# Second expert layer: rows gathered as normed/raw pairs, gated results added in SBUF, finished rows scattered to the output

## The edit

In the second expert layer the raw rows of `X` are stored beside the normed ones, in a table of rows of 256 values, and each of the 32 indirect DMAs gathers rows of both, in sorted order, each tile into a place of its own. The gate of each pair's rows is brought into sorted order by 32 more matmuls on one-hot tables. ScalarE, in place of VectorE, copies the turned tiles out of PSUM. VectorE multiplies a pair's result by its gate and adds it to the raw rows in SBUF, and 32 indirect DMAs scatter the finished tiles to the output. The stores to `routed_out`, the gathers by `pos` and the stores of `X` to the output are gone there, and the loops of this layer are written out. The first expert layer stays as it was.

```diff
-        r_delta = sb("r_delta", [P, NB, T])
-        r_du = sb("r_du", [P, NB, T])
-        r_xm = sb("r_xm", [P, NB, T])
-        r_zs = sb("r_zs", [P, NB, T])
+        regions = sb("regions", [P, 4, NB, T])
+        r_delta, r_du, r_xm, r_zs = (regions[:, k] for k in range(4))
...
+        flat = regions[:, :, :, :].rearrange("p a b t -> p (a b t)")
+        couples = flat[:, 2 * NB * T - (E - 1) * 2 * D:2 * NB * T + RT * 2 * D].rearrange("p (k w) -> p k w", w=2 * D)
+        final_xT = flat[:, 0:(RT + E - 1) * P].rearrange("p (k t) -> p k t", t=P)
+        final_rows = couples[:, E - 1:E - 1 + NT, :]
...
+        last_loaded = [sem(f"l_loaded{u}") for u in range(4)]
+        last_xT = sem("l_xT")
+        last_gate_hot, last_gate_ps = sem("l_gate_hot"), sem("l_gate_ps")
+        s_rows = sem("s_rows")
...
-        out_tiles = out.rearrange("b (h p) d -> p (b h) d", p=P)
+        out_rows = out.rearrange("b s d -> (b s) d")
+        both_rows = nc.dram_tensor("both_rows", (T, 2 * D), F32, kind="Internal").ap()
+        both_tiles = both_rows.rearrange("(j p) w -> p j w", p=P)
...
-            keep_normed(ffn[1])
-            routed_tiles(ffn[1])
             for g in range(NG):
                 a, b = g * GT, (g + 1) * GT
-                sp.wait_ge(ffn[1].added, g + 1)
-                sp.dma_start(out_tiles[:, a:b, :], X[:, a:b, :]).then_inc(s_out, 16)
-            sp.wait_ge(s_out, 16 * NG)
+                sp.wait_ge(d_x, g + 1)
+                sp.dma_start(both_tiles[:, a:b, D:2 * D], X[:, a:b, :]).then_inc(s_rows, 16)
+            sp.wait_ge(ffn[1].turn.xs, 1)
+            sp.dma_start(both_tiles[:, :, 0:D], XN).then_inc(kept, 16)
+            sp.wait_ge(s_out, 16 * NT)
...
-            routed(ffn[1])
+            f = ffn[1]
+            pool.wait_ge(s_rows, 16 * NG)
+            pool.wait_ge(f.source, 2)
+            pool.wait_ge(f.kept, 32)
+            for k in range(NT):
+                if k % 3 == 0 and k >= 12:
+                    pool.wait_ge(f.x_ps, k // 3 - 3)
+                pool.indirect_dma_start(out=final_rows[:, k, :], out_offset=None, in_=both_rows,
+                                        in_offset=bass.IndirectOffsetOnAxis(ap=source[:, k:k + 1],
+                                                                            axis=0)).then_inc(last_loaded[k // 3 % 4], 16)
+            for k in range(NT):
+                pool.wait_ge(f.y, min(k + E - 1, RT - 1) // 3 + 3)
+                pool.indirect_dma_start(out=out_rows,
+                                        out_offset=bass.IndirectOffsetOnAxis(ap=source[:, k:k + 1], axis=0),
+                                        in_=final_rows[:, k, D:2 * D], in_offset=None).then_inc(s_out, 16)
...
+                if f.n == 1:
+                    with act.Fori(0, RT // 3) as i:
+                        tiles(i)
+                    return
+
+                def turned_tiles(i):
+
+                    n = min(3, NT - i * 3)
+                    act.wait_ge(f.x_ps, i + 1)
+                    A(final_xT[:, i * 3 + E - 1:i * 3 + E - 1 + n, :],
+                      bank[6][:, 0:n * P].rearrange("p (s t) -> p s t", s=n), ACT.Copy).then_inc(last_xT, 1)
+
+                turned_tiles(0)
+                for i in range(RT // 3):
                     tiles(i)
+                    if i + 1 < TURNS:
+                        turned_tiles(i + 1)
...
-                ch.step(V.tensor_scalar(pair_at, tl_b, float(E), float(P), ALU.add, ALU.mult))
+                if n == 0:
+                    ch.step(V.tensor_scalar(pair_at, tl_b, float(E), float(P), ALU.add, ALU.mult))
+                else:
+                    ch.step(V.scalar_tensor_tensor(out=couple_b, in0=tile_b, scalar=float(E), in1=tl_b, op0=ALU.add,
+                                                   op1=ALU.add))
...
-                ch.step(V.tensor_tensor(pos[:, :], pos[:, :], pair_at, ALU.add))
+                if n == 0:
+                    ch.step(V.tensor_tensor(pos[:, :], pos[:, :], pair_at, ALU.add))
+                else:
+                    ch.step(V.tensor_copy(gate_part[:, 0], gate[:, :]))
...
+                if n == 1:
+                    last_layer(f, each)
+                    return
...
+            def last_layer(f, each):
+
+                ch.link(V.tensor_tensor(gate_rest, gate[:, :], gate_part[:, 0], ALU.subtract))
+                wide = (NT // R8, RT, R8)
+
+                def over_couples(v):
+                    return col(v.rearrange("p (q r) -> p q r", r=R8), 2).broadcast_to([P, *wide])
+
+                ch.step(V.tensor_copy(gate_part[:, 1], gate_rest))
+                ch.link(V.tensor_tensor(hot_couple, col(couples_k, 1).broadcast_to([P, *wide]), over_couples(couple_b),
+                                        ALU.is_equal))
+                ch.link(V.tensor_tensor(gate_part[:, 2], gate_rest, gate_part[:, 1], ALU.subtract))
+                for c in range(3):
+                    V.tensor_tensor(gate_hot[:, c], hot_couple, over_couples(gate_part[:, c]),
+                                    ALU.mult).then_inc(last_gate_hot, 1)
+
+                def behind_of(i):
+
+                    three = dve.value_load(etab[0:1, i:i + 1], min_val=0, max_val=E ** 3 - 1)
+                    return [three % E, three // E % E, three // (E * E)]
+
+                def weights(i, behind):
+
+                    if i > 0:
+                        dve.wait_ge(f.h_ps, i * 3)
+                    for s in range(3):
+                        last = V.tensor_copy(W1x[:, s:s + 1], W1s[:, bass.ds(behind[s], 1), :])
+                    last.then_inc(f.x, 1)
+
+                def added(i, behind):
+
+                    apart(dve, f.y_ps, i + 1)
+                    for s in range(3):
+                        p = i * 3 + s
+                        row = couples[:, bass.ds(behind[s] + p, 1), D:2 * D].rearrange("p a d -> p (a d)")
+                        last = V.scalar_tensor_tensor(out=row, in0=bank[LAST_Y_BANK[i % 2]][:, s * P:(s + 1) * P],
+                                                      scalar=gate_of[:, p:p + 1], in1=row, op0=ALU.mult, op1=ALU.add)
+                        if s < 2:
+                            ch.link(last)
+                    last.then_inc(f.y, 1)
+                    dve.wait_ge(f.y, i + 3)
+
+                behind = behind_of(0)
+                weights(0, behind)
+                dve.wait_ge(last_gate_ps, 1)
+                parts = bank[GATE_BANK][:, 0:3 * RT].rearrange("p (c k) -> p c k", c=3)
+                ch.link(V.tensor_copy(gate_of, parts[:, 0]))
+                for c in range(1, 3):
+                    ch.link(V.tensor_tensor(gate_of, gate_of, parts[:, c], ALU.add))
+                for i in range(RT // 3):
+                    if i + 1 < RT // 3:
+                        following = behind_of(i + 1)
+                        weights(i + 1, following)
+                    added(i, behind)
+                    behind = following
...
-            for g in range(NG):
-                gathered_group(ffn[1], g)
-                dve.sem_inc(ffn[1].added, 1)
...
+            def last_layer(f):
+
+                pe_.sem_inc(f.y, 2)
+
+                def turned_tiles(i):
+
+                    n = min(3, NT - i * 3)
+                    pe_.wait_ge(last_loaded[i % 4], i // 4 * 48 + 16 * n)
+                    if i > 0:
+                        pe_.wait_ge(last_xT, i)
+                    for s in range(n):
+                        last = tr(bank[6][:, s * P:(s + 1) * P], final_rows[:, i * 3 + s, 0:D], ident[:, :])
+                    last.then_inc(f.x_ps, 1)
+
+                turned_tiles(0)
+                for j in range(NT):
+                    q, r = j // R8, j % R8
+                    if j == 0:
+                        pe_.wait_ge(last_gate_hot, 3)
+                    last = mm(bank[GATE_BANK][:, 0:3 * RT], hot_place[:, q, :, r], gate_hot[:, :, q, :, r],
+                              start=(j == 0), stop=(j == NT - 1))
+                last.then_inc(last_gate_ps, 1)
+                for i in range(RT // 3):
+                    three = pe_.value_load(etab[0:1, i:i + 1], min_val=0, max_val=E ** 3 - 1)
+                    behind = [three % E, three // E % E, three // (E * E)]
+                    pe_.wait_ge(f.x, i + 1)
+                    pe_.wait_ge(last_xT, min(i + 1, TURNS))
+                    if i > 0:
+                        pe_.wait_ge(f.h, i * 3)
+                    for s in range(3):
+                        rows_of = final_xT[:, bass.ds(behind[s] + (i * 3 + s), 1), :].rearrange("p a t -> p (a t)")
+                        for c in range(FC):
+                            last = mm(bank[s][:, c * P:(c + 1) * P], W1x[:, s, c * P:(c + 1) * P], rows_of,
+                                      start=True, stop=True)
+                        last.then_inc(f.h_ps, 1)
+                    if i + 1 < TURNS:
+                        turned_tiles(i + 1)
+                    pe_.wait_ge(f.y, i + 1)
+                    for s in range(3):
```

(37 more changed lines are left out.)

## What the kernel has to compute

```python
x = x + _L0_attn_a_ref(_layernorm(x, axis=-1), qk, ov)
x = x + _L0_ffn_ref(_layernorm(x, axis=-1), Wg, W1, W2)
x = x + _L0_attn_b_ref(_layernorm(x, axis=-1), ...)
x = x + _L0_ffn_ref(_layernorm(x, axis=-1), Wg, W1, W2)     # the change acts here

def _L0_ffn_ref(x, Wg, W1, W2):        # T = 4096, E = 8, D = 128, F = 256, cap = 512
    probs = jax.nn.softmax(xt @ Wg, axis=-1)
    _, top_idx = jax.lax.top_k(probs.T, cap)
    ...                                # tok2exp: one expert for each token
    for e in range(E):
        gate = jnp.where(tok2exp == e, weights, 0.0)
        h = jax.nn.gelu(xt @ W1[e], approximate=False) @ W2[e]
        out = out + gate[:, None] * h
```

## The kernel as it stood

| what | value |
|---|---|
| time, median of 3 runs (lowest to highest) | 889.12 us (885.26 to 889.12) |
| the profiled execution's own time | 885.85 us |
| its span in the profile | 884.1 us |
| busy in the span: TensorE, VectorE, ScalarE, GpSimd | 651.7, 676.6, 562.1, 457.0 us |
| packets of the DMA queue that GpSimd fills | 4,096, 8.40 MB |

### One profiled run, no edit

The page is one execution under the profiler, slowest core; times in us unless marked ns, Lnnn a source line. Parts: engine busy times, 40 slices in busy tenths (PEclk is TensorE's granted clock), DMA queues, the critical chain, the costliest instruction groups (busy, mean ns, idle before and its releaser), DMA issues.

```text
span 884.1 us, 14512 instructions
## 1 busy us (share of the span) xinstructions
PE 651.7 (74%) x4539; PEld 532.8 (60%) x4540; DVE 676.6 (77%) x1628; ACT 562.1 (64%) x1197; POOL 457.0 (52%) x317
## 2 busy tenths in 40 slices
PE   3997126956989688989999998989899981169600
PEld 2787016852433487888888887878777760058500
DVE  6875783538978799999999999999987767835222
ACT  1565821333789999999999999999455538313200
POOL 4000006727300399999999999999510000067174
PEclk9999556987999699999999999999999995569955
DMA  8100032321100133333333333334400000314233
GB/s 232 15 1 1 1 95 63 104 60 50 31 1 10 37 104 108 101 109 104 107 100 108 102 102 108 99 105 129 135 1 1 1 1 1 95 48 106 65 101 83
DMA packets 62024, 62.48 MB, mean 71 GB/s; under 512 B 9415, under 2 KB 43018, under 8 KB 61962
## 3 DMA queue, kind: packets, MB, share of 16 engines
q1 hardware_dynamic: 57866, 53.30, 20.9%
q0 software_dynamic: 4096, 8.40, 3.7%
HBM read 50.01 MB, written 11.67 MB: 70 GB/s over the span
## 4 chain that ended last, share of the span: by engine, by line
PE 40%; ACT 23%; DVE 17%; POOL 8%; issue 7%; DMA 3%; DVEq 0%; POOLq 0%; SPq 0%; ACTq 0%
ACT work L867 11%; POOL r_zs L624 5%; ACT dBuT L850 4%; PE decay_ps L1638 4%; ACT wfold L850 4%; PE y_ps L1864 3%; PE y_ps L1780 3%; DVE work L1085 3%; PE y_ps L1629 3%; PE decay_ps L1761 3%; DVE work L1376 3%; PE decay_ps L1767 2%; POOL work L645 2%; PE bank L1792 1%; PE decay_ps L1852 1%
## 5 line engine op out<-in xcount | busy, mean ns | idle before, releaser
L1376 DVE TENSOR_TENSOR_SCAN work<-work,decay_ps 128x1024 f32<-128x1024 f32 x128 | 287.8, 2270 | 5.3 <-ACT work L867 2.8
L645 POOL TENSOR_TENSOR work<-work,C_bc 128x1024 f32<-128x1024 f32 x86 | 203.6, 2381 | 3.0 <-DVE work L1376 2.2
L619 POOL DMA_INDIRECT work<-normed_rows,source x64 | 61.9, 967 | 254.0 <-DVE source L1199 234.7
L867 ACT ACTIVATE work<-r_delta,Aneg 128x510 f32<-128x510 f32 x256 | 169.5, 712 | 10.0 <-DVE work L1376 9.1
L1780 PE MATMUL y_ps<-ident,work 128*128 128x128 f32 x1024 | 133.3, 273 | 2.6 <-POOL work L645 2.0
L1780 PEld LDWEIGHTS y_ps<-ident,work 128*128 128x128 f32 x1024 | 115.7, 141 | 4.5 <-POOL work L645 4.3
L645 POOL TENSOR_TENSOR work<-work,win_s 128x1024 f32<-128x1024 f32 x42 | 100.0, 2382 | 2.0 <-DVE work L1376 1.5
L624 POOL DMA_INDIRECT r_zs<-routed_out,pos x64 | 61.3, 958 | 53.2 <-DMA routed_out<-work 34.3
L850 ACT ACTIVATE wfold<-duT,B_T 128x256 f32<-128x256 f32 x176 | 76.6, 499 | 0.1
L850 ACT ACTIVATE dBuT<-duT,B_T 128x256 f32<-128x256 f32 x176 | 76.6, 498 | 0.0
L745 ACT ACTIVATE work<-y_ps 128x256 f32<-128x256 f32 x52 | 20.0, 384 | 82.0 <-PE y_ps L1629 80.5
(11 more groups left out here) (317 smaller groups left out, 1414.1 us busy)
## 6 DMA issues: line engine op xcount, KB each, us to landing
C_bc<-routed_out SPq DMA_DIRECT2D x86, 256.0 KB, 3.1
win_s<-routed_out SPq DMA_DIRECT2D x42, 256.0 KB, 3.2
routed_out<-work SPq DMA_DIRECT2D x26, 192.0 KB
r_du<-in_L_ffn_W SPq DMA_DIRECT2D x32, 128.0 KB, 3.8
normed_rows<-r_zs SPq DMA_DIRECT2D x2, 2048.0 KB, 8.7
X<-in_L_attn_a_input_data SPq DMA_DIRECT2D x4, 512.0 KB, 6.0
out<-X SPq DMA_DIRECT2D x8, 256.0 KB, 2.3
work<-normed_rows,source POOLq DMA_INDIRECT x64, 2.6
```

Of the source, the lines that this page charges most:

```text
L619: pool.indirect_dma_start(out=xin[:, i % 2, s, :], out_offset=None, in_=normed_rows, in_offset=bass.IndirectOffsetOnAxis(ap=source[:, k:k ...
L645: pool.tensor_tensor(h[:, m % 4], h[:, m % 4], col(C_bc[m % 3]).broadcast_to([P, NB, G]), ALU.mult).then_inc(c_hC, 1)
L867: last = A(o, d, ACT.Exp, scale=Aneg[:, b, n:n + 1])
L1376: V.tensor_tensor_scan(h[:, m % 4].rearrange("p b t -> p (b t)"), decay[:, m % 2].rearrange("p b t -> p (b t)"), decay_ps[:, m % 2].rearra ...
```

## A guess before measuring

Bound by GpSimd's indirect DMAs and the hole between their series: the last of 64 starts at 777.49 + 63 x 1.26 = 856.9 us; 2.6 to land and some 3.2 behind give about 863 span, 866 us device time, range 859 to 875.

## Measured

New time over old: 0.9837, so faster.

The changed kernel takes 872.0 us in the median of four runs (869.62 to 874.65). The kernel before, timed once more beside it, takes 887.69 us in the median of four (885.26 to 889.12). The ratio is 0.9837, with a 95% interval of 0.9815 to 0.9858: faster by 1.4 to 1.9%, some 15.7 us. The forecast was 866 us with a range of 859 to 875.

The account below looks back on a forecast made before the run.

Parts of the forecast that it names:

- the number of indirect DMAs stays and each costs the same: Last expert layer, GpSimd: 32 gathers and 32 scatters replace 32 and 32 gathers, at 1.26 us each.
- The way to a slower kernel: Last layer's scatters: double-size rows or scattered writes cost 2.0 us per scatter, 24 us more, giving 890 us; chance of slower 0.03.
- TensorE's and VectorE's new work stays off the path: Last layer: gate matmuls delay TensorE by some microseconds at most, unseen by scatters starting 40 us after the first gather.
- the addition and the output store behind the last gather come off the end: End of the last layer: an addition of 1.14 us and an output store of 2.3 us vanish behind the last landing.
- pause or two on the queue: GpSimd's queue of indirect DMAs: possible pauses that would make the span 864 us in place of about 863.
- the hole between the series: Last layer, GpSimd: the 17.5 us wait behind the store, before the second series of indirect DMAs, is taken away.

## Looking back

### Why the prediction held, and where its sum was off

**The main cause.** The kernel is faster because GpSimd no longer waits between its two series of 32 indirect DMAs in the last layer. Before, the second series gathered results in token order, and could begin only when the last of 13 stores of results had landed: 17.5 us of idle time. After the change a finished tile is scattered in the order in which tiles are computed, so the second series follows the first at once (0.31 us). This was shown both ways: with all scatters held until the last results are there, the changed kernel idles 19.4 us and takes 891.6 us, more than the 885.6 us of the kernel before beside it; and the kernel before with only that wait taken away (its second series gathered from a table that was there already) takes 869.7 us, 0.9822 of before, where the full change has 0.9837 (0.9815 to 0.9858).

**That the number of indirect DMAs stays and each costs the same: right.** It had been put at 1.26 us for each. Gathers of rows twice as long hold GpSimd for 0.966 us (0.964 before, both without the first few) and scatters for 0.972, each with 0.30 us of issue: 1.28 us from one scatter to the next. The way to a slower kernel, scatters at 2.0 us each, did not come about.

**That TensorE's and VectorE's new work stays off the path: right.** The 32 gate matmuls take 6.8 us in front of the first turn, and the last additions end 61.2 us after the routing list against 58.3 us for the last store before. No scatter waited for a result; the first one starts 41.3 us after the first gather, and by then the turns are far ahead of it.

**That the addition and the output store behind the last gather come off the end: wrong.** The prediction took 3.4 us off for them (1.14 and 2.3). The time from the start of the last indirect DMA to the end of the span is 9.26 us before and 9.28 us after. It is 9.26 us also in the kernel before with the additions left out, whose output stores are out long before; that kernel takes 885.1 us, 0.9995 of before (0.9978 to 1.0012). In the profiles of all five kernels run (before, after and three variants) the DRAIN instruction with which GpSimd's queue closes the program ends 8.08 us after its last indirect DMA, and the span 0.23 us later. Behind the output store SyncE still waited 2.9 us for the other engines, so removing the addition and the store gave nothing. The tail had been read from the chain of waits, which ends at the last addition, at 878.6 us, and says nothing of the 5.5 us behind it; the sum took 2.3 of them for a store on the path.

**The rest of the difference.** The prediction's sum would have made the stretch from the routing list (the list of rows that the gathers go by) to the end 21.1 us shorter, with a span of 863 in place of 884.1 us; in the profiles it is 16.0 us shorter (106.9 to 90.9). Of the 5.1 us, 3.1 are the end just named (9.2 in place of 6.1 us). The 64 indirect DMAs take 80.9 us from the first start to the last, where 79.4 were taken: 0.7 us of that are the first two gathers, which took 1.17 and 1.40 us, 0.5 the scatters and 0.3 single gathers of 1.03 us. The first gather also starts 0.75 us after the list and not 0.26. The "pause or two on the queue" for which the prediction added 1 us did not come: what looks like one in the chain of waits is the closing DRAIN, and the DMAs around it start 1.26 us apart before and 1.27 after. With the 5.1 us in place of that allowance the forecast would have been 868 us of span, or 870 us of device time, against runs of 869.62 to 874.65 us and their median of 872.0. So the mechanism that carries the forecast, the hole between the series, was right, and the range of 859 to 875 was wide enough for what the sum lacked.

**The late start in the profile is not the work of the changed layer.** The routing list is ready 4.8 us later in the profiled execution after. Some 1.6 us of that were lost by 304 us (the same scan on VectorE starts at 303.75 us after and 302.17 before); the kernel before without the additions starts it at 303.63. Most of the rest was lost in the state space block, where VectorE stood still for 3.44 us without waiting for anything that the profile shows, and TensorE and ScalarE ran dry behind it. The chain of waits there, of the kernel after:

```profile
327.88 2.03 DVE dBuT L1478
329.91 3.44 issue
333.36 0.41 DVE regions L1469
```

TensorE's granted clock fell behind this pause and not ahead of it (start:end, length, busy us and count of PE, PEld, DVE, ACT, POOL, granted clock, DMA share, GB/s). First the kernel before:

```profile
330.00:333.00 3.00, 3.00 (x30) 3.00 (x29) 3.00 (x3) 3.00 (x8) 3.00 (x2) 1.00 0.31 102
333.00:336.00 3.00, 2.67 (x23) 2.24 (x21) 3.00 (x2) 3.00 (x6) 3.00 (x2) 1.00 0.40 130
```

and the kernel after:

```profile
330.00:333.00 3.00, 0.26 (x3) 0.02 (x1) 3.00 (x1) 0.95 (x3) 3.00 (x2) 1.00 0.46 131
333.00:336.00 3.00, 2.23 (x14) 1.83 (x14) 3.00 (x4) 0.00 (x1) 0.29 (x1) 0.77 0.35 118
336.00:339.00 3.00, 2.89 (x18) 2.92 (x19) 3.00 (x3) 2.73 (x6) 2.96 (x2) 0.66 0.00 0
339.00:342.00 3.00, 3.00 (x28) 2.85 (x27) 3.00 (x3) 3.00 (x8) 3.00 (x2) 1.00 0.32 101
```

TensorE was busy for 0.26 of the 3 us up to 333 us, still at 1.00 (2.4 GHz); then the clock was at half of that (1.2 GHz) for some 3 us, and at 1.00 again from 339 us. The kernel before with only the hole closed, in which all code up to the last layer is that of before, has the same pause (3.45 us, at 328.19 us) and a fall behind it (0.57 from 333 to 336 us); the kernel before without the additions has neither there. What causes the pause is not shown. So a profile of one execution of each kernel must not be compared by its span alone; the stretch behind a landmark, here the routing list, can be. The medians leave at most 2.4 us for a later start of the changed kernel as a rule: against the 16.0 us behind the list they show 15.7 us beside one timing of the kernel before, and 13.6 us if the later timing of 885.59 us is taken.

### What to carry to other kernels

When two long series on one queue have a hole between them, ask what the first element of the second series really needs: an order in which it needs only what is already finished (scatter in the order of computing, in place of gather in the order of use) closes the hole with the same number of transfers, and here it gave about all of the gain, 16 us. Before counting what stands behind the last transfer as saved, look at what else holds the program's close: measure from the start of the last transfer to the end of the span, and take off only what exceeds the slowest engine's way to the close.

### What the runs showed of the hardware

- The program's end comes 9.26 to 9.28 us after the start of GpSimd's last indirect DMA in all five profiles, whether that was a gather or a scatter, and whether an addition and a store followed it or not. In each of them the end of GpSimd's closing DRAIN stands 8.08 us behind the end of that DMA; why it takes so long no run here shows.
- An indirect DMA of 128 rows costs GpSimd's time by the DMA and not by the bytes here: 0.964 us with rows of 512 B, 0.966 us with rows of 1 KB, 0.972 us for a scatter of 512 B rows. The Trainium skill, "Perfetto Trace Analysis", section "DMA Instruction — SWDGE (GPSIMD)", says that the profiler's end of such an instruction is the end of descriptor generation and not of the data movement. The trace agrees: a scatter's 0.97 us of busy time stands beside 2.2 us to landing.
- The first two gathers after the change took 1.17 and 1.40 us, against 1.04 and 0.96 in the kernel before, while VectorE computed the tables of the gates (products of 128 x 1248 bf16). The changed kernel with scatters held has the same 1.18 and 1.41. The Trainium skill, "SBUF — State Buffer", section "SBUF: two separate sides", says that GpSimd cannot write descriptors while VectorE holds the ports they share in its two-port modes. That this slowed them is not shown: beside the second gather (784.26 to 785.66 us) VectorE ran the products, of two inputs each, up to 785.56 and a copy from 785.47 only. It is some 0.7 us in all.
